# Queries turned by VectorE and a DMA through HBM, their products in the first FFN, keys first in each recurrence step

### Which function is being tuned?

```python
def gdn_recurrence(q, k, v, alpha, beta):
    def step(S, inp):
        q_t, k_t, v_t, a_t, b_t = inp
        kS = einsum('bhk,bhkv->bhv', k_t, S)
        bk = (b_t[..., None] * k_t)[..., :, None]
        S = a_t[..., None, None] * (S - bk * kS[..., None, :]) + bk * v_t[..., None, :]
        return S, einsum('bhk,bhkv->bhv', q_t, S)
    ...
def attn(x):                       # T=512, D=128, 8 heads, K=V=128
    n = layernorm(x, ln1_w, ln1_b)
    q = l2norm(silu(n @ Wq)); k = l2norm(silu(n @ Wk)); v = silu(n @ Wv)
    beta, alpha = sigmoid(n @ Wb), sigmoid(n @ Wa)
    x = x + gdn_recurrence(q, k, v, alpha, beta).reshape(b, t, H * V) @ Wo
    return x + gelu(layernorm(x, ln2_w, ln2_b) @ W1 + b1) @ W2 + b2
def ffn(x):                        # 128 -> 512 -> 512 -> 512 -> 128
    h = silu(x @ w1.T * w1_s) * (x @ w2.T * w2_s)
    h = gelu(h @ h1.T * h1_s); h = gelu(h @ h2.T * h2_s)
    return h @ w3.T * w3_s
x = x + 0.5 * ffn(layernorm(x))    # x: [8, 512, 128], float32
x = x + attn(layernorm(x))
x = x + 0.5 * ffn(layernorm(x))
```

### What does the change do?

The query half of the TensorE transposes goes, with the ScalarE copies behind it. VectorE transposes 32x32 blocks of the unit queries into a buffer, one DMA writes that to HBM and four read it back with the blocks in their turned places. The products of keys and queries run in the last eight slots of the first FFN (for the last element, in its second FFN). The growth factors are exponentiated once on 32 rows and spread by DMA, and the queries are scaled with them after the inversion. In a step the keys are projected first and turned in the same step; the queries are projected later in it.

```diff
+STEP_ORDER = (2, 3, 0, 1, 4, 5)
-    return ALONE.index((c, i)) if b == 0 else 6 * c + i
+    return ALONE.index((c, i)) if b == 0 else 6 * c + STEP_ORDER.index(i)
...
+            def q_store(b, c):
+
+                sp.wait_ge(q_turned, (b - 1) * NC + c + 1)
+                sp.dma_start(q_rows[c, :, :], mid[:, :]).then_inc(q_out, 16)
+
+            def q_load(b, c):
+
+                sp.wait_ge(q_out, 16 * ((b - 1) * NC + c + 1))
+                blocked = q_rows[c, :, :].rearrange("(r x) (u k p) -> k x u r p", r=NBLK, u=H, k=NBLK)
+                for k in range(NBLK):
+                    sp.dma_start(QET[BS * k:BS * k + BS, H * c:H * c + H, :].rearrange("x u (r p) -> x u r p", r=NBLK),
+                                 blocked[k]).then_inc(q_in[c % 2], 16)
+
+            def e_store(b):
+
+                sp.wait_ge(n_eT, b)
+                if b > 1:
+                    sp.wait_ge(e_in, 16 * (b - 1) * (NC - 1))
+                sp.dma_start(e_rows, eT[:, :]).then_inc(e_out, 16)
+
+            def e_load(b, c):
+
+                if c == 1:
+                    sp.wait_ge(e_out, 16 * b)
+                    sp.wait_ge(F["f1"]["hid"], KB * min(b + 2, B))
+                else:
+                    sp.wait_ge(p_qe, b * (NC - 1) + c - 1)
+                sp.dma_start(erow, e_rows[H * c:H * c + H, :].rearrange("h i -> (h i)").partition_broadcast(128)
+                             ).then_inc(e_in, 16)
+
+            def P(b):
+                grow_in(b, 1)
+                for c in range(1, NC):
+                    blocks(b, c - 1)
+                    q_store(b, c - 1)
+                    if c == 1:
+                        e_store(b)
+                    if c < NC - 1:
+                        grow_in(b, c + 1)
+                    q_load(b, c - 1)
+                blocks(b, NC - 1), blocks_in(b)
+                q_store(b, NC - 1), q_load(b, NC - 1), e_load(b, 1)
...
             def SP(s, p):
                 if p is not None:
-                    norm(p, 0), mask(s, p, 0), scaled_k(s, p, 0)
-                    for c in range(1, NC):
+                    for c in range(NC):
                         norm(p, c)
-                        if c > 1:
-                            scaled_q(p, c - 1)
-                        mask(s, p, c)
                         if c < NC - 1:
                             scaled_k(s, p, c)
+                        mask(s, p, c)
                 M_residual(s)
                 if p is not None:
-                    pool.wait_ge(p_am, p * 16 + 16)
+                    norm(p, NC)
+                    pool.wait_ge(p_dk, p * 2 * NC + 2 * NC)
                 M_bias(s)
                 if p is not None:
-                    scaled_q(p, NC - 1), invert(p)
+                    invert(p)
+                    for c in range(1, NC):
+                        scaled_q(p, c)
...
+            def unit_k(b, c):
+                dve.wait_ge(p_norm, (b - 1) * NG + c + 1)
+                dve.tensor_tensor(krow[c], krow[c], rnorm[:, 0:H].unsqueeze(2).to_broadcast([128, H, 128]), ALU.mult
                                   ).then_inc(p_unit, 1)
+
+            def unit_q(b, c):
+                u = slice(H * c, H * c + H)
+                n = (b - 1) * NC + c
+                dve.wait_ge(p_norm, (b - 1) * NG + c + 2)
+                dve.tensor_tensor(QET[:, u, :], QET[:, u, :], rnorm[:, H:].unsqueeze(2).to_broadcast([128, H, 128]), ALU.mult
+                                  ).then_inc(q_unit, 1)
+                dve.wait_ge(q_unit, n + 1)
+                if n > 0:
+                    dve.wait_ge(q_out, 16 * n)
+                dve.transpose(mid[:, :], QET[:, u, :].rearrange("p h n -> p (h n)")).then_inc(q_turned, 1)
...
+            def SP_first(s, p):
+                if p is not None:
+                    unit_blocks(p)
+                joined(s, AHEAD), new_state(s, 0, 0)
+                if p is not None:
+                    squares(p, 0)
+                new_state(s, 0, 1)
+                if p == 1:
+                    LN_F1(2)
+                if p is not None:
+                    unit_k(p, 0)
+                joined(s, AHEAD + 1), attended(s, 0)
+
+            def SP_step(s, p, c):
+                rhs(s, c, 0), rhs(s, c, 1)
+                if p is not None:
+                    squares(p, c), decayed_k(p, c - 1)
+                if c < NC - 1:
+                    new_state(s, c, 0), new_state(s, c, 1)
+                if p is not None:
+                    unit_k(p, c), unit_q(p, c - 1)
+                attended(s, c)
+
             def SP(s, p, f1):
-                for c in range(NC):
-                    if c == 0 and p is not None:
-                        unit_blocks(p)
-                    if c > 0:
-                        rhs(s, c, 0), rhs(s, c, 1)
-                    if c == 1 and p is not None:
-                        unit(p, 0)
-                    if c > 0 and p is not None:
-                        squares(p, c)
-                    if c == 0:
-                        joined(s, AHEAD)
-                    if c < NC - 1:
-                        new_state(s, c, 0), new_state(s, c, 1)
-                    if c == 0:
-                        joined(s, AHEAD + 1)
-                    if c == 0 and p is not None:
-                        squares(p, 0)
-                    if c == 0 and p == 1:
-                        LN_F1(2)
-                    if c > 0 and p is not None:
-                        decayed(p, c - 1, 0), unit(p, c), decayed(p, c - 1, 1)
-                    attended(s, c)
-                LN_M(s)
-                if f1 is not None:
-                    dve.wait_ge(p_kd, p * (NC - 1) + NC - 1)
-                    gating("f1", f1, 0)
-                if p is not None:
-                    decayed(p, NC - 1, 0), decayed(p, NC - 1, 1)
-                if f1 is not None:
-                    for o in range(1, KB):
-                        gating("f1", f1, o)
-                M_result(s)
+                SP_first(s, p)
+                for c in range(1, NC):
+                    SP_step(s, p, c)
+                LN_M_moments(s)
                 if f1 is None:
-                    LN_F2(s)
-                if p is not None:
-                    move(p), carry(p)
-                if f1 is not None:
-                    LN_F2(s)
+                    if p is not None:
+                        decayed_k(p, NC - 1)
+                    LN_M_rows(s)
+                    if p is not None:
+                        squares(p, NC), unit_q(p, NC - 1)
+                    M_result(s), LN_F2(s)
+                    if p is not None:
+                        move(p), carry(p)
+                    return
+                gating("f1", f1, 0), LN_M_rows(s), gating("f1", f1, 1), decayed_k(p, NC - 1)
+                gating("f1", f1, 2), gating("f1", f1, 3), squares(p, NC), unit_q(p, NC - 1)
+                M_result(s), move(p), carry(p), LN_F2(s)
+
+            def F1_end(f1):
+                p = f1 - 1
+                decayed_q(p, 0, 0), decayed_q(p, 0, 1), decayed_q(p, 1, 0), decayed_q(p, 1, 1)
+                gating("f2", f1 - 2, 0), decayed_q(p, 2, 0), gating("f2", f1 - 2, 1)
+                decayed_q(p, 2, 1), decayed_q(p, 3, 0), decayed_q(p, 3, 1), F1_result(f1)
...
-            def growth(b, c):
-
-                u = slice(H * c, H * c + H)
-                act.wait_ge(d_mask, b * NC + c + 1)
-                act.activation(QET[:, u, :], grow, ACT.Exp).then_inc(d_eg, 1)
...
                         layer1("f2", b - 2, 1)
                     slot("f1", b, s)
+                    if s >= FFN_SLOTS - 2 * NC:
+                        keys_queries(b - 1, (s - FFN_SLOTS + 2 * NC) // 2, s % 2)
...
-            def turn(b, c, i):
-
-                n = 4 * c + i
-                if i == 0:
+            def turn(b, c, g):
+
+                if g == 0:
                     pe.wait_ge(p_unit, b * NC + c + 1)
-                if i < 2 and c > 0:
-                    pe.wait_ge(p_am, b * 16 + 4 * c - 1 + i)
-                if i >= 2:
-                    pe.wait_ge(p_trc, b * 4 * NC + n - 1)
+                if c > 0:
+                    pe.wait_ge(p_dk, b * 2 * NC + 2 * c - 1 + g)
+                else:
+                    pe.wait_ge((j_dve, j_act)[g], b * NS)
                 for h in range(4):
-                    last = pe.transpose(bank[6 + n % 2][:, 128 * h:128 * h + 128], qk[c % 2][:, 1 - i // 2, 4 * (i % 2) + h, :],
-                                        ident[:, :])
+                    last = pe.transpose(bank[6 + g][:, 128 * h:128 * h + 128], krow[c][:, 4 * g + h, :], ident[:, :])
                 last.then_inc(p_tr, 1)
 
-            def products(b, c, g):
-
-                for s in range(2):
-                    if g == 0:
-                        pe.wait_ge(p_trc, b * 4 * NC + 4 * c + 3 + s)
-                    else:
-                        pe.wait_ge(p_am, b * 16 + 4 * c + 1 + s)
-                    for h in range(4):
-                        u = H * c + 4 * g + h
```

(181 more changed lines are left out.)

162 lines of the change are left out of this document (57 added, 105 removed).

### What does the profiler show before the change?

How to read it: one execution, slowest core, us unless ns; L and a number is a source line. 1 busy time by engine, 2 the same in 40 slices (tenths; PEclk the granted TensorE clock), 3 DMA queues, 4 the chain that set the end, 5 groups by cost and what they waited for, 6 DMA issues and landing times.

```text
span 1570.9 us, 26169 instructions
## 1 busy us (share of the span) xinstructions
PE 1480.4 (94%) x10558; PEld 1020.0 (65%) x10558; DVE 783.6 (50%) x2328; ACT 747.6 (48%) x1258; POOL 566.9 (36%) x634
## 2 busy tenths in 40 slices
PE   7998899999999999999999999999999999878968
PEld 3456787557865678557875578656785578735944
DVE  3566466345645375534773456453755337631330
ACT  2576256335662457435663356624574356621222
POOL 0046134812456035530448123560355304580000
PEclk9999899999999999999999999999999999988979
DMA  5212011021012011120010210120110201102000
GB/s 164 91 45 51 16 30 25 27 52 35 21 34 64 4 36 34 32 51 22 31 24 27 52 35 21 34 64 4 35 34 25 51 22 31 27 11 51 8 0 7
DMA packets 119465, 56.24 MB, mean 36 GB/s; under 512 B 95152, under 2 KB 110000, under 8 KB 119344
## 3 DMA queue, kind: packets, MB, share of 16 engines
q1 hardware_dynamic: 119344, 54.57, 13.3%
HBM read 39.74 MB, written 14.81 MB: 35 GB/s over the span
## 4 chain that ended last, share of the span: by engine, by line
PE 44%; issue 28%; POOL 17%; DVE 7%; ACT 3%; DMA 1%; SPq 0%; DVEq 0%; POOLq 0%; ACTq 0%
POOL blkT L471 8%; POOL blkP L468 7%; PE bank L1304 6%; PE bank L1176 6%; PE bank L1278 5%; PE bank L1205 4%; PE bank L1291 3%; PE bank L1346 3%; PE bank L1355 3%; PE bank L1338 3%; PE bank L1322 2%; DVE big L686 2%; PE bank L1330 2%; PE bank L1313 2%; POOL rnorm L427 1%
## 5 line engine op out<-in xcount | busy, mean ns | idle before, releaser
L1176 PE MATMUL bank<-big,h 128*128 128x512 f32 x992 | 445.0, 598 | 4.8 <-DMA TB<-t_back 4.8
L1176 PEld LDWEIGHTS bank<-big,h 128*128 128x128 f32 x992 | 183.8, 190 | 214.1 <-issue 207.2
L427 POOL TENSOR_TENSOR rnorm<-ssq,mhalf 128x16 f32<-128x16 f32 x28 | 81.4, 2907 | 562.2 <-DVE ssq L680 562.2
L1278 PE MATMUL bank<-wqkv,nT 128*128 128x512 f32 x336 | 164.6, 599 | 0.0
L471 POOL TENSOR_TENSOR blkT<-blkT,blkP 128x31 f32<-128x31 f32 (+15 forms) x248 | 135.3, 546 | 19.4
L468 POOL TENSOR_TENSOR blkP<-blkA,blkT 128x31 f32<-128x31 f32 (+15 forms) x248 | 123.2, 497 | 32.6 <-DMA blkA<-blocks_out 13.8
L1205 PE MATMUL bank<-xT,w 128*128 128x512 f32 x256 | 122.4, 621 | 12.8 <-DVE big L582 8.7
L1009 ACT ACTIVATE big<-bank 128x512 f32<-128x512 f32 x112 | 66.2, 597 | 126.4 <-PE bank L1278 126.3
L796 DVE TENSOR_SCALAR TB<-bank 32x512 f32<-32x512 f32 (+1 forms) x48 | 33.1, 689 | 178.4 <-PE bank L1593 93.1
L671 DVE BATCH_NORM_STATS2 bst<-big 128x6 f32<-128x128 f32 x448 | 89.2, 275 | 65.1 <-ACT big L1009 65.1
L927 ACT ACTIVATE big<-bank,cols 128x512 f32<-128x512 f32 x64 | 43.0, 687 | 132.9 <-PE bank L1176 95.0
(11 more groups left out here) (209 smaller groups left out, 2636.7 us busy)
## 6 DMA issues: line engine op xcount, KB each, us to landing
rows_or_g<-g_rows SPq DMA_DIRECT2D x28, 512.0 KB, 3.7
blocks_out<-R SPq DMA_DIRECT2D x128, 32.0 KB, 1.7
blkA<-blocks_out SPq DMA_DIRECT2D x8, 512.0 KB, 3.2
t_back<-blkT SPq DMA_DIRECT2D x8, 512.0 KB, 2.7
r_back<-blkA SPq DMA_DIRECT2D x8, 512.0 KB, 3.1
R<-r_back SPq DMA_DIRECT2D x32, 128.0 KB, 3.9
TB<-t_back SPq DMA_DIRECT2D x24, 128.0 KB, 3.6
xin<-in_x SPq DMA_DIRECT2D x8, 256.0 KB, 3.3
```

Of the source, the lines that this page charges most:

```text
L427: pool.tensor_tensor(rnorm[:, :], ssq[:, :], mhalf[:, :].to_broadcast([128, 2 * H]), ALU.pow).then_inc(p_norm, 1)
L1176: last = pe.matmul(bank[bk + i][:, :], w[:, k, 128 * o:128 * o + 128], src[:, k, :], start=(k == 0), stop=(k == KB - 1))
L1278: pe.matmul(bank[4 + n % 2][:, :], nT[:, 128 * c:128 * c + 128], wqkv[:, i // 2, 512 * (i % 2):512 * (i % 2) + 512], start=True, stop=True ...
```

### What were the times without the change?

| what | value |
|---|---|
| time, median of three | 1566.8 us |
| profiled execution: its time, its span | 1572.61 us, 1570.9 us |
| TensorE matmul busy | 1480.4 us (94%) |
| VectorE busy | 783.6 us (50%) |
| ScalarE busy | 747.6 us (48%) |
| GpSimd busy | 566.9 us (36%) |
| DMA packets, moved | 119465, 56.24 MB |
| main DMA queue, share of 16 engines | 13.3% |

### Faster or slower?

Faster: a run takes 2.7% less time than it did.

The kernel after takes 1524.32 us (median of four, 1523.33 to 1525.31) against 1566.54 us beside it: ratio 0.9729, 95% interval 0.9712 to 0.9746.

A forecast was written before the change was run, and what follows sets the result against it. TensorE was taken to set the time, busy 1480.4 of 1570.9 us. Saving 24.4 us of transposes and 5 us of old waits, less about 9 us of new ones, gave 20 us net: 1547 us, range 1533 to 1566.

The forecast's parts named there:

- Transposes, forecast 24.4 us off the limiting engine: TensorE, seven batch elements: 224 query transposes go, 28 groups of eight at 0.87 us, saving 24.4 us.
- Query products only move, out of the recurrence into the first FFN: TensorE: query products leave the recurrence steps for the first FFN and fill the same time there.
- A recurrence step falls from 21.19 to 18.6 us: TensorE, recurrence step: 0.87 us of transposes and 1.74 us of moved products leave, 21.19 to about 18.6 us.
- Old waits gone, forecast 5 us in all: TensorE's waits for the scaled rows, 7.1 us in all before the change, go; 5 us counted as saved.
- New waits, forecast 9 us for a key chain that must fit into one step: Recurrence: keys projected, squared, normalised and turned within one step, a 17 to 19 us loop; about 9 us of new stalls.
- The inversion on GpSimd starts as early as before: GpSimd: the start of the inversion is not delayed by the change; no time was put on it.
- The added DMA has room: DMA: the transfers added by the change fit beside the existing ones; no time was put on them.
- The strongest slower way put forward: Key chain, slowed by VectorE and GpSimd, stalls TensorE 2 us in each of 21 steps: about 1583 us; slower 0.10.

### Why was the prediction wrong?

A steady element is one of those in the middle of the program; its time is the distance between the first MLP products of two successive elements on TensorE. The main cause: the change shortens a steady element from 183.26 to 176.73 us, 6.53 us, of which 3.48 us are TensorE time of the 32 query transposes and 3.04 us are waits of TensorE for VectorE that the new order ended. Five such periods are 32.6 us of the 42.2 us between the medians. The rest lies in the elements at both ends, where moved products and the granted clock mix with the change.

The forecast added up 24.4 us of transposes, 5 us of old waits gone and 9 us of new ones against them. The direction and the first term were right. The two terms for waits failed: together they were put at a loss of 4 us, and five steady elements alone gained 5 x 3.04 = 15.2 us from waits.

*Transposes, forecast 24.4 us off the limiting engine: right in size.* Eight transposes hold TensorE for 0.87 us by the distance between starts. With the 224 key transposes done twice, the new kernel took 0.87 us more for a step, 19.40 instead of 18.53, and 3.31 us more for an element. What the sum left out is that the full price is paid only in the new order: with three of four query transposes left out of the old kernel an element fell by 1.3 us and not by the counted 2.6, because the end of its recurrence waited for VectorE anyway (34.51 us as before).

*Query products only move, out of the recurrence into the first FFN: right.* In a steady element the stretch that takes them in grew by 7.15 us, eight groups at 0.89 us, and no wait came with them.

*A recurrence step falls from 21.19 to 18.6 us: right*, 18.53 us.

*Old waits gone, forecast 5 us in all: this term failed by the most.* It was 3.04 us in each steady element, 15.2 us over five; at the two ends it was not measured apart. The forecast read "a recurrence step runs without a gap" from the second step, and the idle time of one line (7.1 us before the turns). It did not follow the first step and the end of the recurrence:

- The first step lost 1.41 us, because VectorE's scaling of the first chunk took 4.43 us beside GpSimd's mask, which had started 0.06 us earlier. The forecast had the scaling at 2.28 us, from a step where it started 0.21 us ahead of the mask. With the mask put after the keys' scaling in the old kernel the scaling took 2.29 us and the step 21.19 instead of 22.60 us. The new order squares eight key heads between the two state copies and scales only the keys before their turn, and its first step has no wait either.
- The end lost 2.45 us (34.52 us for 32.07 us of TensorE work), of which a gate of the first FFN that stood behind the last decayed products on VectorE made the 1.44 us wait. With that gate put ahead of the last half of them as well, the old kernel's element fell to 180.13 us. The new kernel loses 0.83 us there, for 25.88 us of work.

Both reorderings, without a single transpose gone, saved 3.12 us per element and 1.4% of the whole (ratio 0.9860, 95% interval 0.9812 to 0.9908). With the 3.31 us by which an element of the new kernel grew when its transposes were doubled, that is 6.43 us beside the 6.53 us measured. Neither edit is what the change did line by line, so it is shown that the waits were worth this much and could be ended by order alone; which single line of the change ended each was not tried.

*New waits, forecast 9 us for a key chain that must fit into one step: none came in the steady elements, so this term failed too.* The 9 us had no reason of their own: the same forecast spoke of about 1 us per element, 7 us over seven elements, and called that less than the 7.1 us of old waits that would go. The loop from one chunk's keys to the next was estimated at 17 to 19 us, and its length in the trace lies there: in the step shown, ScalarE's SiLU of the keys starts at 403.85 and 422.24, 18.39 us apart, each operation of the loop starting within 0.2 us of the end of the one before it. The mistake was to charge waits for a loop that may be as long as the step. In this step it is 0.14 us shorter, and the keys are scaled 2.1 us before TensorE turns them (413.25 against 415.38 us). The kernel after, its timelines of VectorE, GpSimd and ScalarE, from one chunk's keys to the next (they answer to the squares, power and scaling of the old step, 3.19, 2.91 and 2.28 us):

```profile
404.97 1.65 DVE L731 BATCH_NORM_STATS2 bst<-big 128x6 f32<-128x128 f32 x8 [2.21 <-ACT big L1092]
406.53 1.63 DVE L731 BATCH_NORM_STATS2 bst<-QET 128x6 f32<-128x128 f32 x8
...
412.03 1.22 DVE L745 TENSOR_TENSOR big<-big,rnorm 128x1024 f32<-128x1024 f32 x1
413.16 1.22 DVE L752 TENSOR_TENSOR QET<-QET,rnorm 128x1024 f32<-128x1024 f32 x1
414.41 1.25 DVE L757 STREAM_TRANSPOSE mid<-QET 128x1024 f32<-128x1024 f32 x1
```

```profile
408.93 2.90 POOL L482 TENSOR_TENSOR rnorm<-ssq,mhalf 128x16 f32<-128x16 f32 x1 [8.87 <-DVE ssq L740]
413.32 2.81 POOL L501 TENSOR_TENSOR KD<-big,kds 128x1024 f32<-128x1024 f32 x1 [1.49 <-DVE big L745]
416.10 2.35 POOL L491 TENSOR_TENSOR MT<-rows_or_g,maskf 128x1024 f32<-128x1024 f32 x1
```

```profile
403.85 1.08 ACT L1092 ACTIVATE big<-bank 128x512 f32<-128x512 f32 x2
...
418.48 2.45 ACT L1082 ACTIVATE MT<-MT,biasj 128x128 f32<-128x128 f32 x8
420.95 1.28 ACT L1092 ACT_TABLE_LOAD   x1
422.24 1.08 ACT L1092 ACTIVATE big<-bank 128x512 f32<-128x512 f32 x2
```

Keys, squares, power, scaling, the scaled copy, the mask and the exponentials follow one another through three engines; GpSimd's part from the power to the mask's end is 408.93 to 418.45. VectorE's own transpose of 1024 columns is 1.25 us and fits between the scaling and the next sum. That the step would stop falling near 18.39 us if TensorE had still less to do is a guess from this trace and was not tried.

In the first recurrence, which is not a steady one, the feared wait did come. At the turn of its last chunk GpSimd's mask started 0.07 us before VectorE's scaling of the keys, which took 3.36 us instead of 1.22, and TensorE waited 2.81 us. The kernel after, VectorE, GpSimd and TensorE:

```profile
252.55 3.36 DVE L745 TENSOR_TENSOR big<-big,rnorm 128x1024 f32<-128x1024 f32 x1 [1.82 <-POOL rnorm L482]
252.48 2.34 POOL L491 TENSOR_TENSOR MT<-rows_or_g,maskf 128x1024 f32<-128x1024 f32 x1
255.96 1.09 PE L1356 MATMUL bank<-ident,big 128*128 128x128 f32 x8 [2.81 <-DVE big L745]
```

In the six later elements the same scaling starts 0.45 to 0.47 us ahead of that mask (430.25 against 430.71 us in one of them) and takes 1.22 us. So half a microsecond in who starts first kept the wait away from that turn in those elements; the forecast had not worked this out, and in that part the better outcome is luck.

*The inversion on GpSimd starts as early as before: not quite, and without effect.* In the steady elements it starts 2.2 to 3.4 us behind the first MLP product instead of 0.9 us, and no wait of TensorE comes of it.

*The added DMA has room: right.* The main queue's share went from 13.3% to 25.2%, and no wait of TensorE in a steady element ends with one of the new transfers.

The strongest slower way put forward, a key chain slowed by VectorE and GpSimd holding each other up, was the right mechanism at the wrong address: it was the old kernel that paid for it, 1.41 us in the first step of each steady element, and the new one only in its first recurrence.

### What carries over to other kernels?

Read the limiting engine's waits over a whole period, not over the step that looks typical: here step 2 had none, and the first step and the end held 3.9 us per element. When work is taken off that engine, count per stretch whether it or another engine ends the stretch: the same transposes were worth their full time in the steps and for nothing at the end, until the order there changed as well. A loop through other engines need not cost anything while it is shorter than the step: here one of 18.39 us beside a step of 18.53 us cost nothing. Where two engines hold each other up, take the price of an operation from rows of both starting orders, since half a microsecond decided between 1.22 and 3.36 us.

### What did the runs show of the hardware?

VectorE's product of two SBUF tensors (the scaling) beside GpSimd's sum (the mask) took 4.43 us where it took 2.29 us alone, longer by 2.14 us, about the whole sum (2.35 us), which had started 0.06 us earlier and was not slowed. Two steps on in the same trace the scaling started first, at 419.41 us, and took 2.28 us; there it is the mask that took longer, 4.29 us (GpSimd, kernel before):

```profile
419.62 4.29 POOL L435 TENSOR_TENSOR MT<-rows_or_g,maskf 128x1024 f32<-128x1024 f32 x1 [0.52 <-DMA rows_or_g<-g_rows]
```

The Trainium skill, page "SBUF — State Buffer", section "Who interferes with whom", says that a VectorE instruction with two SBUF inputs contends with a GpSimd instruction that reads SBUF, that the shared ports are an exclusive lock, and that issue order decides who blocks. The traces agree, with 4.43 against 2.29 us for the one and 4.29 against 2.35 us for the other.

The kernel before spread over 12.9 us on the chip of the experiments (1565.93 to 1578.78 us) with the granted clock at 0.980 to 0.971, while its steady period kept within 0.02 us in its trace. In a program whose clock varies at both ends, small gains are safer read from a period than from a median.
